# Hypergraph stage: feature rows brought to the edges by broadcasting transfers, blend factor in PSUM, neighbouring steps at other turns

## The chip, the core and the metric

The program runs on one core of one Trainium2 chip, in one launch. The metric is the device time of a whole execution in microseconds, and the lower the better. The engines are TensorE (PE, matrix products into PSUM), VectorE (DVE), ScalarE (ACT), GpSimd (POOL) and SyncE (SP, which here only issues transfers). They run side by side, each works through its own program in order, and they meet by semaphores. All data is float32.

## The reference, cut to what matters

The model has four stages, each followed by `x = layernorm(x + stage(x))`: a hypergraph attention, a multi-head attention over the graph, a causal stage and a Chebyshev convolution. Only the first is touched. With B = 8, N = 1024 nodes, E = 64 edges and 64 features:

```python
h = x @ W                                               # (B, N, 64)
s = leaky_relu(h @ a_node, 0.2)
alpha = softmax(where(H.T > 0, s[:, None, :], NEG), axis=-1)
agg = einsum('ben,bnf->bef', alpha, h)                  # one row for each edge
beta = sigmoid((h @ a_gn)[:, None, :] + (agg @ a_ge)[:, :, None])      # (B, E, N)
all_he = elu(beta[..., None] * h[:, None, :, :] + (1.0 - beta[..., None]) * agg[:, :, None, :])
industry = einsum('nm,bmf->bnf', adj / deg, x @ W_ind)
coefs1 = softmax(where(H > 0, attn_scores(elu(agg))[:, None, :], NEG), axis=-1)
g = einsum('bne,benf->bnf', coefs1, all_he)
pair = stack([industry, g], axis=2)
coefs2 = softmax(attn_scores(pair), axis=-1)            # attn_scores: tanh(f @ fcW + fcb) @ av
out = einsum('bnk,bnkf->bnf', coefs2, pair)
```

The array `all_he` has 8 x 64 x 1024 x 64 elements, and it is formed feature by feature.

## The kernel before, in words

`hypergraph_attention` takes the batch in four pairs of elements. Partitions 0 to 63 (`lane(0)`) hold the 64 edges of the pair's first element and partitions 64 to 127 (`lane(1)`) those of the second; the 1024 nodes lie along the free side. Each pair has 64 turns, one for each feature f. In a turn:

- PE, `spread(turn)` (L535 to L547): four products with `pick`, a constant of ones that has been laid out so that row f of `hT` (h transposed, features on partitions, `hT[p % 2][k]`) comes to all 64 edge partitions of its element, into the PSUM tile `ps_c`. The wait ahead of it is for the shift before it, since there is one `ps_c`.
- DVE, `shift(turn)` (L909 to L918): `shifted = (ps_c - agg[:, f]) * beta`, issued two turns ahead, into a ring of three tiles.
- ACT (L737, L740): a Relu of `shifted + agg[:, f]` into `reluv` and an Exp of it into the one PSUM tile `ps_e`.
- DVE (L942): `elu1 = min(ps_e, 1) + reluv`, in a ring of two.
- POOL (L333): `weighted = elu1 * coef`, in a ring of eight.
- PE, `add_four` (L550): every four turns, and 7 or 9 turns behind, the sums over the edges into `ps_g`, for each half of the nodes.

The engines also carry smaller steps between the turns, at fixed turn numbers `i` from 0 to 63. `setup_at(p + 1, i)` makes what the next pair needs: scores and softmax over nodes, `agg`, h transposed (`keep_h`, turns 26 and 34), the edge coefficients `coef` (copied at 46 and 48), the blend factor `beta` (tanh on ACT at 50 and 52, then `0.5 * t + 0.5` on POOL at 52) and the rows `ind_rows` (54 and 56). `convolve_at(p, i)` makes the neighbourhood mean `indT` of the pair at hand, in 16 products over turns 0 to 18 in `ps_b`. `post_at(p - 1, i)` finishes the pair before: `keep_sum` at turn 3 (`gT`, L867), the tanhs of the second attention (22 to 28 and 36 to 42), differences of shares (30 to 32, 44 to 46), `blend` (L872, 32 and 46), turning back to rows (`turn_back`, PE, 51 and 55), `add_x` (L881, 49 and 53), and the layer norm (54 to 61). Pair 0's setup runs ahead of the loop, and pair 3's finish behind it.

The order on each engine is thus written out by hand. On PE, `spread(turn)` comes first in a turn, then `add_four`, setup, convolution, post. SP loads the adjacency and x, stores the transposed adjacency, and then waits for pair after pair to load x again and store y.

Ahead of the loop DVE writes the constants (L803 to L807): `perm`, `pick` (64 x 64 x 64, in two copies), `perm_half`, and last `agg_gate`, whose semaphore `h_consts` PE's first scores (L362) wait for.

Of the kernel before, what the change touches and what calls it, by code (L numbers as in the profile page):

```python
# [12 lines left out]
P = 128  # L13
# [56 lines left out]
def hypergraph_attention(nc, bank, io, adjT_dram, flag, x_in, x_out):  # L70

    ctx = ExitStack()
    with ctx:
        def sb(name, shape, dt=F32):
            return ctx.enter_context(nc.sbuf_tensor(name, shape, dt))

        def halves(name):
            return [sb(f"{name}{k}", [P, N]) for k in range(2)]
# [4 lines left out]
        pick = sb("h_pick", [P, C, EDGES])  # L83
# [25 lines left out]
        logits = z_pair[:, 0:2, :].rearrange("p a n -> p (a n)")  # L109
        h_rows = z_pair[:, 2:4, :].rearrange("p a (t n) -> p (a t) n", n=P)  # L110
# [30 lines left out]
        odd, diagonals, unused = shifted[1], shifted[2], reluv[0]  # L141
# [37 lines left out]
        def feature(i):  # L179
# [8 lines left out]
        e = events(bank, " ".join(f"a_loaded{t}" for t in range(NT)) + " h_w_loaded h_H_loaded h_zeroed h_ident_ready h_w_zeroed h_ones_ready h_half_ready h_c_zeroed "  # L188
# [9 lines left out]
                         "h_spread_ready h_shift_ready h_relu_ready h_exp_ready h_elu_ready h_w_ready h_added")  # L198
# [29 lines left out]
        with nc.Block() as block:  # L228

            @block.sync  # L230
            def _(sp):
# [39 lines left out]
            def _(pool):  # L271
# [5 lines left out]
                nc.gpsimd.memset(agg_diag[:, :], 0.0).then_inc(e["h_half_ready"], 1)  # L277
                nc.gpsimd.memset(collect[:, :, :], 0.0).then_inc(e["h_c_zeroed"], 1)
# [7 lines left out]
                def setup_at(s, i):  # L286
# [8 lines left out]
                    if i == 52:  # L295
# [1931 lines left out]
```

## Time and profile before

| | |
|---|---|
| median of 3 runs | 3097.53 us (3097.07 to 3100.36) |
| profiled execution | 3097.98 us, span 3096.2 us |
| hypergraph stage in it | from 0 to about 880 us |
| its loop, first shift to last elu | 85.4 to 836.8 us |
| DVE busy over the span | 2413.5 us (78%) |
| PE, ACT, POOL busy over the span | 86%, 65%, 65% |

The page of the profile gives busy times and groups of instructions by line and tile. `L917` is line 917 of the kernel. "Idle before" is how long the engine stood still ahead of such instructions, and the arrow names the one whose semaphore came last. PEclk is the granted clock of TensorE, in tenths or hundredths of full speed (1.00 is 2.4 GHz, 0.50 is 1.2 GHz). A timeline lists instructions by start time from the start of the span. Busy time of an instruction can overlap the start of the next on the same engine by some 0.1 us. A float32 matmul is two instructions in the trace.

### The profile page before, as it was taken

To read this page: it belongs to the slowest core of one execution; us is meant where nothing else is said; L and a number is where in the kernel's file an instruction comes from. 1 tells how busy PE (TensorE), PEld (TensorE's weight loads), DVE (VectorE), ACT (ScalarE), POOL (GpSimd) and SP (SyncE) were. 2 spreads that over 40 slices of the span, in tenths; PEclk is the share of its full clock that TensorE was granted. 3 is DMA by queue.
4 is the path that set the end of the run, shared out by engine and by line. 5 is a ranking of instruction groups with operands and counts; after the bars stand their busy time and mean duration, and the time that the engine had idled before them with its cause. 6 is when DMAs were issued, how large, how long until landed. Compare 5 with 4: busy or idle time off the path is not lost. (4 is left out here: it accounts for less than half of the span.)

```text
span 3096.2 us, 66367 instructions
## 1 busy us (share of the span) xinstructions
PE 2672.9 (86%) x27587; PEld 1201.2 (39%) x27587; DVE 2413.5 (78%) x2730; ACT 2002.8 (65%) x2747; POOL 2011.7 (65%) x1476
## 2 busy tenths in 40 slices
PE   5878878878659999999999999999999759599997
PEld 3212222211124444444444444444444347374443
DVE  5798988989749898999889998999989411331998
ACT  3788887878637887888878878788888411220110
POOL 0688888888737778878778787887878523300000
PEclk7989999999879999999999999999999879699999
DMA  4000000000040020020200202002010130400000
GB/s 133 8 1 8 1 11 4 8 8 8 14 106 2 2 30 8 2 40 2 39 2 2 39 2 39 2 2 39 2 22 2 22 92 1 117 8 1 4 11 14
DMA packets 178949, 66.35 MB, mean 21 GB/s; under 512 B 165074, under 2 KB 174546, under 8 KB 178642
## 3 DMA queue, kind: packets, MB, share of 16 engines
q1 hardware_dynamic: 177058, 61.83, 9.9%
q8 instruction: 221, 3.62, 0.5%
q14 instruction: 86, 0.70, 0.1%
q10 hardware_dynamic: 1584, 0.20, 0.0%
HBM read 47.33 MB, written 14.68 MB: 20 GB/s over the span
## 5 line engine op out<-in xcount | busy, mean ns | idle before, releaser
L1528 DVE CUSTOM_DVE_ANT_0 g_tile<-g_ps_s,g_fence 128x1024 f32<-128x1024 f32 x576 | 705.3, 1225 | 164.1 <-PE g_ps_s L1162 95.4
L1540 DVE STREAM_TRANSPOSE g_turned<-g_tile 128x1024 f32<-128x1024 f32 x576 | 714.4, 1240 | 2.0 <-POOL g_tile L1465 1.5
L1319 ACT ACTIVATE g_tile<-g_tile,g_least 128x1024 f32<-128x1024 f32 x576 | 658.8, 1145 | 74.1 <-DVE g_least L1528 74.1
L1465 POOL TENSOR_TENSOR g_tile<-g_tile,g_row_inv 128x1024 f32<-128x1024 f32 x360 | 682.9, 1897 | 28.2
L333 POOL TENSOR_TENSOR h_weighted<-h_elu,h_coef 128x1024 f32<-128x1024 f32 x256 | 605.8, 2373 | 114.5 <-DVE h_elu L942 102.9
L1162 PE MATMUL g_ps_s<-g_x_fold,g_query 64*128 64x512 f32 x2048 | 567.7, 639 | 11.3 <-DVE g_least L1528 10.2
L1194 PE MATMUL g_ps_m<-g_turned,g_x_value 32*64 32x256 f32 x16384 | 525.1, 383 | 22.0 <-issue 18.1
L1459 POOL TENSOR_TENSOR g_row_inv<-g_row_sum,g_minus_one 128x1 f32<-128x1 f32 x576 | 322.1, 560 | 285.7 <-ACT g_tile L1319 284.0
L1194 PEld LDWEIGHTS g_ps_m<-g_turned,g_x_value 32*64 32x64 f32 x16384 | 343.5, 131 | 305.9 <-issue 264.0
L546 PE MATMUL h_ps_c<-h_hT,h_pick 64*64 64x512 f32 x2048 | 290.3, 638 | 148.7 <-DVE h_shifted L917 148.4
L917 DVE SCALAR_TENSOR_TENSOR h_shifted<-h_ps_c,h_agg,h_beta 128x1024 f32<-128x1024 f32 x256 | 327.4, 1279 | 53.6 <-PE h_ps_c L546 45.5
L740 ACT ACTIVATE h_ps_e<-h_shifted,h_agg 128x1024 f32<-128x1024 f32 x256 | 285.4, 1115 | 73.6 <-DVE h_elu L942 72.9
L737 ACT ACTIVATE h_reluv<-h_shifted,h_agg 128x1024 f32<-128x1024 f32 x256 | 293.6, 1147 | 60.6 <-DVE h_shifted L917 54.2
L942 DVE SCALAR_TENSOR_TENSOR h_elu<-h_ps_e,h_reluv 128x1024 f32<-128x1024 f32 x256 | 312.6, 1221 | 22.3 <-ACT h_ps_e L740 7.0
L1162 PEld LDWEIGHTS g_ps_s<-g_x_fold,g_query 64*128 64x128 f32 x2048 | 167.5, 187 | 246.2 <-issue 203.1
L1326 ACT ACTIVATE g_tile<-g_tile,g_row_inv 128x1024 f32<-128x1024 f32 x216 | 246.6, 1142 | 21.9 <-POOL g_row_inv L1459 18.0
L1954 POOL TENSOR_TENSOR k_rstd<-k_var,k_minus_half 128x8 f32<-128x8 f32 x8 | 13.1, 1638 | 366.6 <-DVE k_var L2159 366.6
L2059 PE MATMUL k_ps_a<-k_pool_w,k_gT 128*128 128x512 f32 x512 | 230.3, 593 | 0.0
L546 PEld LDWEIGHTS h_ps_c<-h_hT,h_pick 64*64 64x64 f32 x2048 | 54.2, 134 | 359.0 <-DVE h_shifted L917 334.8
L1335 ACT ACTIVATE g_mixed<-g_ps_m 128x512 f32<-128x512 f32 x144 | 78.2, 595 | 178.2 <-PE g_ps_m L1194 178.2
L557 PE MATMUL h_ps_g<-h_weighted,h_collect 128*32 128x512 f32 x1024 | 148.2, 655 | 8.5 <-POOL h_weighted L333 8.5
L1493 POOL TENSOR_TENSOR g_below<-g_below,g_cat 128x1024 f32<-128x1024 f32 x63 | 149.7, 2377 | 0.0
(343 smaller groups left out, 3118.7 us busy)
## 6 DMA issues: line engine op xcount, KB each, us to landing
g_x_value<-x SPq DMA_DIRECT2D x32, 256.0 KB, 6.2
g_h_value<-g_hidden SPq DMA_DIRECT2D x32, 256.0 KB, 5.8
h_weighted<-in_adj SPq DMA_DIRECT2D x8, 512.0 KB, 10.2
adjT<-h_adjT SPq DMA_DIRECT2D x8, 512.0 KB, 5.8
g_graph<-in_adj SPq DMA_DIRECT2D x8, 512.0 KB, 7.7
c_adjT<-adjT SPq DMA_DIRECT2D x1, 4096.0 KB, 14.0
k_adjT<-adjT SPq DMA_DIRECT2D x1, 4096.0 KB, 16.2
h_x_rows<-in_x SPq DMA_DIRECT2D x10, 256.0 KB, 3.8
```

The lines of the kernel that those rows point to most:

```text
L333: nc.gpsimd.tensor_tensor(weighted[turn % (2 * QUADS)][:, :], elu1[turn % 2][:, :], coef[p % 2][:, :], ALU.mult).then_inc(e["h_w_ready"], 1)
L546: mm = nc.tensor.matmul(ps_c[lane(k), half_cols(m)], pick[lane(m), feature(turn), :], hT[p % 2][k][lane(m), :], start=True, stop=True, til ...
L737: nc.scalar.activation(reluv[turn % 2][:, :], shifted[turn % 3][:, :], ACT.Relu, bias=at).then_inc(e["h_relu_ready"], 1)
L917: nc.vector.scalar_tensor_tensor(shifted[turn % 3][:, :], ps_c[:, :], agg[p % 2][:, feature(turn):feature(turn) + 1], beta[p % 2][:, :], A ...
L942: nc.vector.scalar_tensor_tensor(elu1[turn % 2][:, :], ps_e[:, :], 1.0, reluv[turn % 2][:, :], ALU.min, ALU.add).then_inc(e["h_elu_ready"], 1)
L1162: mm = nc.tensor.matmul(ps_s[n % 2][:, r * HN:(r + 1) * HN], query[index(u) % 2][half, i * P:(i + 1) * P], score_rhs(u)[half, :], start=Tr ...
L1194: mm = nc.tensor.matmul(ps_m[k * C:(k + 1) * C, g, 0:NT * ROWS], value(u)[rows, m, :], turned[index(u) % 2][rows, m, :, :].rearrange("p t ...
L1319: nc.scalar.activation(tile[k][:, :], tile[k][:, :], ACT.Exp, bias=least[k][:, :], scale=-1.0, accum_out=row_sum[k][:, :]).then_inc(e["g_p ...
L1459: nc.gpsimd.tensor_tensor(row_inv[k][:, :], row_sum[k][:, :], minus_one[:, :], ALU.pow).then_inc(e["g_inverted"], 1)
L1465: nc.gpsimd.tensor_tensor(tile[k][:, :], tile[k][:, :], row_inv[k][:, :].broadcast_to([P, N]), ALU.mult).then_inc(e["g_scaled_pool"], 1)
L1528: nc.vector.tensor_tensor_reduce(out=tile[k][:, :], in0=ps_s[n % 2][:, :], in1=fence[:, i, :], scale=1.0, scalar=-LOWEST, op0=ALU.add, op1 ...
L1540: nc.vector.transpose(turned[index(u) % 2][:, :, i, :], tile[n % SLOTS][:, :].rearrange("p (m n) -> p m n", n=ROWS)).then_inc(e["g_turned" ...
```

## The change

- `spread` leaves PE and becomes SP's: for each turn and each k, one transfer reads the row of feature f (4 KiB) from a DRAM tensor `h_projected` and writes it to the 64 partitions of its element, straight into the tile `shifted[turn % 8]`. The ring has eight tiles with a semaphore each. A transfer for turn t waits until the Exp of turn t - 8 is done. `hT` is no longer kept in SBUF for the loop: ACT writes it to `kept`, and SP stores it to DRAM (turns 36 and 44 of SP's program, which runs ahead).
- The shift works in place on the tile, and its second operand is the blend factor in `ps_c`, which is free now. ACT writes `0.5 * t + 0.5` there at turn 62, in place of POOL's step at 52. There is one `beta` tile instead of two.
- `pick` and its two copies are gone. `logits` and `h_rows` have tiles of their own.
- Steps at other turns: coef 50 and 52, gate 54 and 56, industry rows 58 and 60; the convolution in 16 single products, eight at turns 0 to 10 in `ps_b`, eight at 36 to 47 in `ps_a`; tanhs at 13 to 19 and 29 to 35, differences one at a time at 21 to 25 and 37 to 43; the turn back in four pieces at 48, 49, 53, 55; blends at 25 and 44, `add_x` at 48 and 54, means at 55, variances at 61.
- SP's loads of x and stores of y now stand between the transfers of the turns.

```diff
-        pick = sb("h_pick", [P, C, EDGES])
-        logits = z_pair[:, 0:2, :].rearrange("p a n -> p (a n)")
+        logits = sb("h_logits", [P, N])
-        shifted = [sb(f"h_shifted{k}", [P, N]) for k in range(3)]
+        shifted = [sb(f"h_shifted{k}", [P, N]) for k in range(RING)]
...
+                def spread(turn):
+
+                    p, i = divmod(turn, C)
+                    if i == 0:
+                        sp.wait_ge(e["h_kept_stored"], 64 * (p + 1))
+                    if turn == RING - 2:
+                        sp.wait_ge(e["a_counted"], NT)
+                        sp.wait_ge(e["h_deg_ready"], 1)
+                    if turn >= RING:
+                        sp.wait_ge(e["h_exp_ready"], turn - RING + 1)
+                    for k in range(2):
+                        sp.dma_start(shifted[turn % RING][lane(k), :], h_dram[p, k, feature(turn), :].partition_broadcast(EDGES)).then_inc(e[f"h_spread{turn % RING}"], 16)
...
+                for turn in range(TURNS):
+                    p, i = divmod(turn, C)
+                    spread(turn)
+                    if i == 12 and p >= 2:
+                        store_y(p - 2)
+                    if i == 16 and p + 2 < PAIRS:
+                        sp.wait_ge(e["h_xT_ready"], 2 * (p + 2))
+                        load_x(p + 2)
+                    if i == 36 and p < LAST:
+                        store_h(p + 1, 0)
+                    if i == 44 and p < LAST:
+                        store_h(p + 1, 1)
+                    if i == 46 and p >= 1:
+                        sp.wait_ge(e["h_zp_ready"], 8 * p)
+                        sp.wait_ge(e["h_gap_ready"], p)
+                        load_again(p - 1)
...
-                CONVOLVED = {0: 1, 2: 1, 3: 2, 4: 1, 6: 1, 7: 2, 11: 2, 12: 1, 14: 1, 15: 2, 16: 1, 18: 1}
+                CONVOLVED = (0, 1, 2, 5, 6, 7, 9, 10, 36, 38, 40, 42, 44, 45, 46, 47)
...
-                DIFFERENCES = {30: (0, 0, 1), 31: (0, 1, 2), 32: (0, 3, 1), 44: (1, 0, 1), 45: (1, 1, 2), 46: (1, 3, 1)}
+                HIDDEN = (13, 15, 17, 19, 29, 31, 33, 35)
+                DIFFERENCES = (21, 23, 24, 25, 37, 39, 41, 43)
+                TURNED_BACK = (48, 49, 53, 55)
...
-                def spread(turn):
...
-                    for m in range(2):
-                        for k in range(2):
-                            mm = nc.tensor.matmul(ps_c[lane(k), half_cols(m)], pick[lane(m), feature(turn), :], hT[p % 2][k][lane(m), :],
-                                                  start=True, stop=True, tile_position=(m * C, k * C))
-                    mm.then_inc(e["h_spread_ready"], 1)
...
+                    if i == 62:
+                        if s >= 1:
+                            act.wait_ge(e["h_shift_ready"], s * C)
+                        act.wait_ge(e["h_gate_tanh"], 2 * (s + 1))
...
+                        nc.scalar.activation(ps_c[:, :], beta[:, :], ACT.Identity, bias=one_half[:, :], scale=0.5).then_inc(e["h_beta_ready"], 1)
...
-                    dve.wait_ge(e["h_spread_ready"], turn + 1)
-                    if turn >= 3:
-                        dve.wait_ge(e["h_exp_ready"], turn - 2)
+                    here = shifted[turn % RING][:, :]
+                    dve.wait_ge(e[f"h_spread{turn % RING}"], 32 * (turn // RING + 1))
...
-                    nc.vector.scalar_tensor_tensor(shifted[turn % 3][:, :], ps_c[:, :], agg[p % 2][:, feature(turn):feature(turn) + 1], beta[p % 2][:, :],
+                    nc.vector.scalar_tensor_tensor(here, here, agg[p % 2][:, feature(turn):feature(turn) + 1], ps_c[:, :],
                                                    ALU.subtract, ALU.mult).then_inc(e["h_shift_ready"], 1)
```

## Rows read from the trace of the kernel before

**Rows 1.** Page, costliest groups: busy us, mean ns | idle before, releaser.
```profile
L333 POOL TENSOR_TENSOR h_weighted<-h_elu,h_coef 128x1024 f32<-128x1024 f32 x256 | 605.8, 2373 | 114.5 <-DVE h_elu L942 102.9
...
L546 PE MATMUL h_ps_c<-h_hT,h_pick 64*64 64x512 f32 x2048 | 290.3, 638 | 148.7 <-DVE h_shifted L917 148.4
...
L917 DVE SCALAR_TENSOR_TENSOR h_shifted<-h_ps_c,h_agg,h_beta 128x1024 f32<-128x1024 f32 x256 | 327.4, 1279 | 53.6 <-PE h_ps_c L546 45.5
```

**Rows 2.** Timeline, turns in which nobody is late: start us, us, what.
```profile
89.13 1.21 DVE L942 SCALAR_TENSOR_TENSOR h_elu<-h_ps_e,h_reluv 128x1024 f32<-128x1024 f32 x1
...
90.38 1.12 ACT L740 ACTIVATE h_ps_e<-h_shifted,h_agg 128x1024 f32<-128x1024 f32 x1
...
91.63 1.21 DVE L942 SCALAR_TENSOR_TENSOR h_elu<-h_ps_e,h_reluv 128x1024 f32<-128x1024 f32 x1
```

**Rows 3.** Timeline, DVE: first shift, turn 3's L867, last elu.
```profile
85.43 1.28 DVE L917 SCALAR_TENSOR_TENSOR h_shifted<-h_ps_c,h_agg,h_beta 128x1024 f32<-128x1024 f32 x1 [1.67 <-PE h_ps_c L546]
...
285.76 1.22 DVE L867 TENSOR_SCALAR h_gT<-h_ps_g 128x1024 f32<-128x1024 f32 x1
...
477.18 1.21 DVE L867 TENSOR_SCALAR h_gT<-h_ps_g 128x1024 f32<-128x1024 f32 x1
...
668.53 1.21 DVE L867 TENSOR_SCALAR h_gT<-h_ps_g 128x1024 f32<-128x1024 f32 x1
...
835.60 1.23 DVE L942 SCALAR_TENSOR_TENSOR h_elu<-h_ps_e,h_reluv 128x1024 f32<-128x1024 f32 x1 [1.66 <-POOL h_weighted L333]
```

**Rows 4.** Who waited for whom, 286 to 477 us: us, times, longest.
```profile
DVE h_shifted L917 <- PE h_ps_c L546: 10.1, 12, 1.5
...
DVE h_y_rows L881 <- PE h_ps_b L504: 3.2, 2, 1.7
...
DVE h_elu L942 <- POOL h_weighted L333: 2.2, 2, 1.8
...
DVE h_elu L942 <- ACT h_ps_e L740: 1.9, 7, 0.6
```

**Rows 5.** The same view, 85.4 to 286 us and 668.5 to 837 us.
```profile
DVE h_shifted L917 <- PE h_ps_c L546: 20.9, 23, 2.5
...
DVE h_shifted L917 <- PE h_ps_c L546: 5.1, 4, 1.5
```

**Rows 6.** Timeline, SP's queue: two transfer issues.
```profile
90.97 0.99 SPq L234 DMA_DIRECT2D h_x_rows<-in_x  x2
```

**Rows 7.** Stretches: busy us of PE, PEld, DVE, ACT, POOL; PEclk, DMA share, GB/s.
```profile
883.00:884.00 1.00, 0.00 (x0) 0.00 (x0) 0.00 (x0) 0.00 (x0) 0.00 (x0) 0.50 0.67 193
...
884.00:885.00 1.00, 0.00 (x0) 0.00 (x0) 0.00 (x0) 0.00 (x0) 0.00 (x0) 0.50 0.98 222
...
891.00:893.00 2.00, 2.00 (x11) 2.00 (x11) 0.69 (x1) 0.00 (x0) 0.00 (x0) 0.50 1.26 142
```

**Rows 8.** DMA issues: count, KB each, median us to landing.
```profile
c_b_row<-in_L_gnn_b SPq DMA_DIRECT2D x2, 32.0 KB, 2.7
...
c_b<-in_L_gnn_b SPq DMA_DIRECT2D x4, 0.2 KB, 2.3
```

**Rows 9.** Timeline, DVE: two elus with a copy of ACT between.
```profile
236.54 1.22 DVE L942 SCALAR_TENSOR_TENSOR h_elu<-h_ps_e,h_reluv 128x1024 f32<-128x1024 f32 x1
...
239.19 1.22 DVE L942 SCALAR_TENSOR_TENSOR h_elu<-h_ps_e,h_reluv 128x1024 f32<-128x1024 f32 x1 [0.23 <-ACT h_ps_e L740]
```

**Rows 10.** Timeline, setup of the first pair and start of the loop.
```profile
28.74 1.03 ACT L629 ACTIVATE h_adjT<-h_ps_g 128x1024 f32<-128x1024 f32 x1
...
29.32 2.29 DVE L804 COPY h_pick<-h_ident 64x4096 f32<-64x4096 f32 x1
...
32.09 2.04 PE L362 MATMUL h_ps_a<-h_xT,h_spread 128*128 128x512 f32 x2 [5.01 <-DVE h_agg_gate L807]
...
37.34 1.19 PE L363 MATMUL h_ps_b<-h_fenceT,h_ident 128*128 128x512 f32 x2
...
83.18 0.60 ACT L688 ACTIVATE h_ind_rows<-h_ps_b 128x512 f32<-128x512 f32 x1 [2.16 <-PE h_ps_b L369]
```

More of the change, by code:

```diff
@@ L127, in hypergraph_attention @@
         coef_rows = alphaT[:, :, :].rearrange("p t (k e) -> p t k e", k=2)
-        hT = [[sb(f"h_hT{a}{k}", [P, HN]) for k in range(2)] for a in range(2)]
+        kept = [sb(f"h_kept{k}", [P, HN]) for k in range(2)]
         agg = [sb(f"h_agg{a}", [P, C]) for a in range(2)]
-        beta, coef, indT = halves("h_beta"), halves("h_coef"), halves("h_indT")
-        shifted = [sb(f"h_shifted{k}", [P, N]) for k in range(3)]
+        beta = sb("h_beta", [P, N])
+        coef, indT = halves("h_coef"), halves("h_indT")
+        shifted = [sb(f"h_shifted{k}", [P, N]) for k in range(RING)]
+        one_half = sb("h_one_half", [P, 1])
         reluv = halves("h_reluv")
@@ L467, in degrees @@
                     mm.then_inc(e["h_deg_ready"], 1)
-                CONVOLVED = {0: 1, 2: 1, 3: 2, 4: 1, 6: 1, 7: 2, 11: 2, 12: 1, 14: 1, 15: 2, 16: 1, 18: 1}
+                CONVOLVED = (0, 1, 2, 5, 6, 7, 9, 10, 36, 38, 40, 42, 44, 45, 46, 47)
                 def convolve_at(p, i):
-                    first = sum(n for at, n in CONVOLVED.items() if at < i)
-                    for step in range(first, first + CONVOLVED.get(i, 0)):
-                        h, t = divmod(step, NT)
-                        if step == 0:
+                    if i in CONVOLVED:
+                        h, t = divmod(CONVOLVED.index(i), NT)
+                        if h == 0 and t == 0:
                             pe.wait_ge(e["h_irows_copied"], 2 * (p + 1))
@@ L479, in convolve_at @@
                                 pe.wait_ge(e["h_y_ready"], 2 * (p - 1))
-                        if step == NT:
-                            pe.wait_ge(e["h_ind_copied"], 2 * p + 1)
-                        mm = nc.tensor.matmul(ps_b[:, :], ind_rows[:, t, :], adjT[:, t, half_cols(h)], start=(t == 0), stop=(t == NT - 1))
+                        if h == 1 and t == 0 and p < LAST:
+                            pe.wait_ge(e["h_hT_copied"], 2 * (p + 2))
+                        mm = nc.tensor.matmul(convolved(h)[:, :], ind_rows[:, t, :], adjT[:, t, half_cols(h)], start=(t == 0), stop=(t == NT - 1))
                         if t == NT - 1:
@@ L497, in difference, with turn_back @@
                         mm.then_inc(e["h_d_ready"], 1)
-                def turn_back(r, h):
-                    for t in range(NT // 2):
+                def turn_back(r, h, first, count):
+                    for t in range(first, first + count):
                         at = (h * NT // 2 + t) * P
@@ L581, in _ @@
                     p, i = divmod(turn, C)
-                    spread(turn)
                     for m in range(2):
@@ L736, in _ @@
                         act.wait_ge(e["h_elu_ready"], turn - 1)
-                    nc.scalar.activation(reluv[turn % 2][:, :], shifted[turn % 3][:, :], ACT.Relu, bias=at).then_inc(e["h_relu_ready"], 1)
+                    nc.scalar.activation(reluv[turn % 2][:, :], shifted[turn % RING][:, :], ACT.Relu, bias=at).then_inc(e["h_relu_ready"], 1)
                     if turn >= 1:
                         act.wait_ge(e["h_elu_ready"], turn)
-                    nc.scalar.activation(ps_e[:, :], shifted[turn % 3][:, :], ACT.Exp, bias=at).then_inc(e["h_exp_ready"], 1)
+                    nc.scalar.activation(ps_e[:, :], shifted[turn % RING][:, :], ACT.Exp, bias=at).then_inc(e["h_exp_ready"], 1)
                     if p < LAST:
@@ L2195, in adjacency_network @@
     with ExitStack() as ctx:
[L2196 removed]
+        bank = [ctx.enter_context(nc.semaphore(f"signal{i}")) for i in range(112)]
         weighted = ctx.enter_context(nc.sbuf_tensor("weighted", [P, 1], I32))
```

176 lines of the change are left out of this document (91 added, 85 removed).

## The prediction, made before the result was known

> **What bounds the kernel now.** The page comes first: of the five stages only the hypergraph stage is touched, and its costliest groups are the 256 turns of its loop [rows 1]. Each turn has one subtraction and multiplication on DVE (L917, the "shift", 1.28 us), a Relu and an Exp on ACT, a second DVE operation (L942, the "elu"), and a product on POOL (L333, 2.37 us). A timeline of turns in which nobody is late gives the period [rows 2]: elu 1.21 us, Exp 1.12 us, next elu, 89.13 to 91.63 = 2.50 us. The Exp may start only when the elu before it has read the one PSUM tile `ps_e`; and elu + shift + two starts fill DVE for the same 2.50 us. So two rings of 2.50 us coincide, with POOL 0.13 us behind them. 256 x 2.50 = 640 us; the loop runs from the first shift at 85.43 to the last elu's end at 836.8, 751.4 us. Where is the rest? By the marks that DVE leaves in turn 3 of each pair [rows 3] a middle pair takes 191.4 us, 31.4 over 160. About half of it is DVE's own side steps for the pairs before and behind. The waits of that stretch name the other half [rows 4]: DVE waited for PE's spreading matmuls 10.1 us in 12 places, for PE's turn back (y_rows) 3.2 in 2, for POOL 2.2, for ACT 1.9. The first pair lost 20.9 us to the spreading in 23 places, the last one 5.1 in 4 [rows 5]. The spreading is short in itself. It is late because PE works in order: spread(turn) stands behind convolutions and the setup of the next pair and may start only after the shift before it has emptied `ps_c`.
>
> **Part 1: rows by transfers.** 1024 matmuls (2048 PE instructions, [rows 1]) and DVE's wait for them go. A middle pair's 12 waits were counted from the end of the last operation, where a good turn also has about 0.09 us, so they are worth 10.1 - 12 x 0.09 = 9.0 us; the first pair's 20.9 - 2.1 = 18.8; the last one's 4.7. The price is 512 transfers of 256 KiB, 0.524 MB a turn. Two transfer issues took 0.99 us of SP's queue [rows 6], under 2.5. SP issues turn t when Exp t-8 is done, and DVE wants it at turn t-2, six turns or 15 us later; single transfers of 256 KB landed in some 3 to 6 us. So latency is hidden; what decides is the rate. A loop of 714 us (below) wants 134.2 MB / 714 us = 188 GB/s, with another 2 MB a pair of x, y and the stored h on top. Stretches bound the rate [rows 7]: 222 GB/s while two 256 KB transfers to 64 partitions each ran (512-byte pieces), 142 while 256-byte pieces went to 32 partitions. The new transfers have 64 partitions and 4 KiB pieces, so the first is nearest: 0.524 / 222 = 2.36 us a turn, 151 us a pair, plus some 9 us for the 2 MB. 160 is under 184, so it is hidden, by a small margin, and I take 0 (0 to far above; rival A). That 64 readers share one DRAM row is seen only in small: a broadcast of 256 bytes to 128 partitions landed in 2.7 us against 2.3 for a 0.2 KB load [rows 8], 32 KB in 0.4 us, 80 GB/s or more from one spot. A row of 4 KiB is 16 such spots.
>
> The Trainium skill, "SBUF — State Buffer", section "Door 1: The DMA port swizzle", says that partitions 0 to 63 reach only 8 of the 16 DMA ports, 196 GB/s at 1 MiB, and that two such transfers to the two halves serialize. By that figure alone a turn's transfers would take an estimated 2.67 us. The row's 222 GB/s agrees within 13%.
>
> **Part 2: blend factor in PSUM.** The shift keeps one SBUF and one PSUM input, swapped; I take 1.28 us again, 0 (0 to 0.07 a turn, the difference to L942's 1.21 in [rows 2]; a shorter one gains nothing, for the Exp ring stays at 2.50). POOL loses one operation a pair, ACT gets one at turn 62, about 1.0 us from start to start, as its Exp of the same size [rows 2] less the overlap with the next. There DVE's first shift of the next pair waits for it: Exp end + 1.0 against elu end at Exp + 1.35. Just hidden.
>
> **Part 3: what ACT then shows.** A side step of ACT delays the next Relu and so the Exp ring. A turn with a 512-column copy ran 2.65 us instead of 2.50 (elu starts 236.54 to 239.19) [rows 9]. From that I estimate that ACT has 0.40 us spare in a turn and shows what is over (a copy costs it half an Exp, 0.5; a tanh 0.6; an Exp 1.1), unless DVE has a side step in the same turn. After the change a middle pair has 12 copies (0.1 each), 7 tanhs or the like (0.2), turn 13 with an Exp and a tanh (1.35), turn 60 with a copy and the square (1.1), and turn 62 (0.6): 5.7 us. About 2.1 of this is visible before already; 3.6 was under the PE waits. The first pair exposes some 3, the last about 0.5.
>
> **Part 4: moved steps.** PE no longer waits for every shift; it is held by `add_four`, which waits for POOL's products 3 turns back. It is 2 to 4 turns ahead of DVE. The turn back is split and finished at 49 and 55 against DVE's 48 and 54. At 55 PE waits for product 51, then needs under 2 us; DVE wants it after elu 54. So the 3.2 us go (3.0 over the usual gap) in each of the three pairs that have the step. The convolution's second half moves to turns 36 to 47 with `ps_a`, which is free between the copies of h at 34 and coef at 50. POOL's chain variance, power, product moves by one turn and keeps its 2.2 us. SP's stores and loads stand between spreads; each wait is on a step that ACT at turn t-8 has behind it.
>
> **Part 5: setup.** DVE no longer writes `pick`: two copies of 2.28 us on the chain, as PE's first scores waited 5.0 us for the memset behind them [rows 10]. PE could start at about 27.3 instead of 32.09. Its clock had fallen by then: the two first matmul instructions took 2.04 us, the last two 1.19. Without the pause the four pairs take some 3.9 instead of 6.4 us. ACT is busy with the adjacency until 29.8 (28.74 + 1.03), so the last scores are there near 31.2 instead of 38.53: 4.7 us (clock low) to 7.3, I take 6.5. The loop's first shift waited for PE at 85.43, and now for ACT's blend factor (the copy before it ends at 83.18 + 0.60, then about 1.1): 0.5 more (0 to 1).
>
> **Sum.** First pair 18.8 - 3 = 15.8, middle ones 2 x (9.0 + 3.0 - 3.6) = 16.8, last 4.7 + 3.0 - 0.5 = 7.2: 39.8. A count from below (turns at 2.50, side steps, ACT, POOL) gives 36 for the same. I take 37, a loop of 714 us, and 7 for setup: 44. The profiled execution took 3097.98 us (span 3096.2), the median of the runs is 3097.53, so the two are taken as one: 3098 - 44 = 3054.
>
> **Rivals.**
> - A, slower: the transfers become the bound. Break-even is where 256 turns of them last as long as the old loop and the setup's gain, 134.2 MB / 758 us = 177 GB/s. For it speaks the 142 GB/s row, and the shared source row; against it the 4 KiB pieces and 222. At 142 a turn takes 3.69 us, the loop 945, the kernel about 3285; at 170, 3.08 us, 789, and 3129.
> - B, nearly bound: the same two transfers ran at 193 GB/s in the stretch before [rows 7], 2.72 us a turn; with 9 us a pair that is 183 us, and a delay of the queue then shows where turns run at 2.50. Four pairs near 183: the loop 730, the kernel 3070; with ring stalls up to 3080. The Trainium skill's page named above is the rule that would do this.
> - C, PE's clock: PE loses the 290 us of L546 [rows 1] out of 751, and where it paused it was granted 0.50 [rows 7]. Matmuls at half speed (2.04 against 1.19, [rows 10]) make keep_sum (turn 3) and the aggregate (turn 20) late by about 1 us each, and cost setup its 2.5: 6 + 3 = 9, so 3063.
> - D, no change: the gain of the spreading is taken up by ACT, POOL and moved steps, one of which waits about 2 us in every eighth turn. Against it: POOL was idle for 114.5 us before L333 [rows 1], 15% of the loop. 3094.
>
> **Chances.** Forecast 0.55 (3044 to 3062), C 0.12, B 0.13, D 0.05, A 0.15. The range of 3044 to 3080 holds the first three, 0.80; the likeliest case's own range stands beside it. The unknown shift (0.07 x 256 = 18 us) lies inside. A measurement tells some 0.2%, 6 us, from no change. Faster 0.80, within 0.05, slower 0.15.
>
> **What would show it.** Right: no DVE wait for a spreading transfer after the first turns; a middle pair of 183 us between the L867 marks; L917 at 1.28 us; the waits of y_rows gone; PE's first scores near 27.3; a share of the DMA engines of 0.6 to 0.95 in the loop at 185 to 200 GB/s. Wrong: idle time of L917 put down to the transfers, growing through a pair (A, B); PE at a clock of 0.5 with DVE waiting for ps_g or ps_a (C); ACT waiting for PE (D); or a shift of another length.

## The result, and the profile after

The median of the kernel before was 3098.95 us (3097.07 to 3107.03, 4 runs), that of the changed one 3048.03 us (3046.71 to 3049.28, 4 runs): the ratio on record is 0.9819, interval [0.9806, 0.9831]. On the 3097.53 us shown above that is 3041.5 us (3037.4 to 3045.2). The forecast was 3054 and its range began at 3044: the sign and most of the mechanism were right, the gain was bigger than the working allowed, by a small margin. The two medians alone would give 0.9836 and 3046.6 us; the record does not show where the ratio differs from them. The profiled execution took 3049.23 us against 3097.98 (span 3047.4 against 3096.2), 48.8 us less.

The page's groups of the changed kernel (busy us, mean ns | idle before and releaser), answering to [rows 1]:

```profile
L379 POOL TENSOR_TENSOR h_weighted<-h_elu,h_coef 128x1024 f32<-128x1024 f32 x256 | 602.8, 2364 | 83.9 <-DVE h_elu L983 75.6
L983 DVE SCALAR_TENSOR_TENSOR h_elu<-h_ps_e,h_reluv 128x1024 f32<-128x1024 f32 x256 | 313.0, 1223 | 39.0 <-ACT h_ps_e L783 13.1
...
L590 PE MATMUL h_ps_g<-h_weighted,h_collect 128*32 128x512 f32 x1024 | 192.5, 845 | 163.2 <-POOL h_weighted L379 163.2
L958 DVE SCALAR_TENSOR_TENSOR h_shifted<-h_shifted,h_agg,h_ps_c 128x1024 f32<-128x1024 f32 x256 | 325.4, 1271 | 1.2 <-ACT h_ps_c L726 1.2
...
h_shifted<-h_projected SPq DMA_DIRECT2D x512, 256.0 KB, 4.1
```

The shift (L958) sat idle 1.2 us in 256 turns where it had sat idle 53.6, and the one wait left is the first, for the blend factor. A transfer landed 4.1 us after its issue. The DVE timeline has the marks that answer to [rows 3]; the last line is the last elu:

```profile
81.19 2.47 DVE L958 SCALAR_TENSOR_TENSOR h_shifted<-h_shifted,h_agg,h_ps_c 128x1024 f32<-128x1024 f32 x2 [1.25 <-ACT h_ps_c L726]
...
266.04 1.22 DVE L909 TENSOR_SCALAR h_gT<-h_ps_g 128x1024 f32<-128x1024 f32 x1
...
447.40 1.22 DVE L909 TENSOR_SCALAR h_gT<-h_ps_g 128x1024 f32<-128x1024 f32 x1 [1.17 <-PE h_ps_g L590]
...
627.45 1.22 DVE L909 TENSOR_SCALAR h_gT<-h_ps_g 128x1024 f32<-128x1024 f32 x1
...
783.92 1.22 DVE L983 SCALAR_TENSOR_TENSOR h_elu<-h_ps_e,h_reluv 128x1024 f32<-128x1024 f32 x1 [1.28 <-ACT h_ps_e L783]
```

| piece | before | after | gain | forecast |
|---|---|---|---|---|
| first shift at | 85.43 | 81.19 | 4.2 | 7 |
| to the first mark | 200.3 | 184.85 | 15.5 | 15.8 |
| two middle pairs | 191.4, 191.35 | 181.4, 180.05 | 10.1, 11.3 | 8.4 each |
| last mark to last elu's end | 168.3 | 157.7 | 10.6 | 7.2 |
| loop | 751.4 | 703.95 | 47.5 | 39.8, taken as 37 |

Who waited for whom on DVE, 266 to 447 us (us, times, longest), answering to [rows 4]:

```profile
DVE h_elu L983 <- POOL h_weighted L379: 3.9, 4, 1.8
DVE h_elu L983 <- ACT h_ps_e L783: 3.1, 11, 1.1
```

The waits for the spreading and for y_rows are gone; POOL's and ACT's grew. The stretches of the four pieces (busy us of PE, PEld, DVE, ACT, POOL; granted clock, DMA share, GB/s):

```profile
81.00:266.00 185.00, 108.87 (x406) 33.27 (x405) 175.41 (x161) 164.46 (x162) 162.66 (x70) 0.69 0.76 197
266.00:447.00 181.00, 115.65 (x449) 37.31 (x447) 169.21 (x161) 159.02 (x164) 163.41 (x71) 0.77 0.78 196
447.00:627.00 180.00, 113.92 (x447) 36.30 (x443) 168.66 (x160) 156.13 (x158) 161.63 (x71) 0.77 0.74 194
627.00:785.00 158.00, 86.19 (x326) 23.52 (x326) 149.34 (x130) 138.11 (x130) 146.69 (x64) 0.73 0.76 186
```

The transfers move 186 to 197 GB/s at a share of 0.74 to 0.78. PE's mean granted clock fell to 0.69 to 0.77 (before: 0.93 to 0.98). DVE is busy 169 of 181 us in a middle pair (before: 169 of 191), so little more than its own work is left there.

### The profile page after: what moved, and what is told of

The parts are those of the page before. It is cut to its first block and busy times, and to the rows that moved or that the text cites. A ratio compares the mean times of both kernels' runs of the same rounds, so it can differ in the third digit from the quotient of the medians.

```text
span 3047.4 us, 62556 instructions
## 1 busy us (share of the span) xinstructions
PE 2499.4 (82%) x25539; PEld 1177.2 (39%) x25539; DVE 2406.8 (79%) x2728; ACT 2004.6 (66%) x2751; POOL 2003.6 (66%) x1473
## 5 line engine op out<-in xcount | busy, mean ns | idle before, releaser
L983 DVE SCALAR_TENSOR_TENSOR h_elu<-h_ps_e,h_reluv 128x1024 f32<-128x1024 f32 x256 | 313.0, 1223 | 39.0 <-ACT h_ps_e L783 13.1
L590 PE MATMUL h_ps_g<-h_weighted,h_collect 128*32 128x512 f32 x1024 | 192.5, 845 | 163.2 <-POOL h_weighted L379 163.2
L958 DVE SCALAR_TENSOR_TENSOR h_shifted<-h_shifted,h_agg,h_ps_c 128x1024 f32<-128x1024 f32 x256 | 325.4, 1271 | 1.2 <-ACT h_ps_c L726 1.2
L780 ACT ACTIVATE h_reluv<-h_shifted,h_agg 128x1024 f32<-128x1024 f32 x256 | 293.5, 1146 | 10.1 <-DVE h_shifted L958 1.5
L1995 POOL TENSOR_TENSOR k_rstd<-k_var,k_minus_half 128x8 f32<-128x8 f32 x8 | 13.1, 1638 | 367.2 <-DVE k_var L2200 367.2
L2137 ACT ACTIVATE k_gT<-k_ps_b 128x256 f32<-128x256 f32 x64 | 24.5, 382 | 175.4 <-PE k_ps_b L2090 175.4
L2211 DVE TENSOR_TENSOR k_probs<-k_ps_a,k_embed 128x1024 f32<-128x1024 f32 x64 | 78.1, 1220 | 68.2 <-PE k_ps_a L2100 68.0
## 6 DMA issues: line engine op xcount, KB each, us to landing
h_weighted<-in_adj SPq DMA_DIRECT2D x8, 512.0 KB, 10.1
```

The source lines that it names most:

```text
L780: nc.scalar.activation(reluv[turn % 2][:, :], shifted[turn % RING][:, :], ACT.Relu, bias=at).then_inc(e["h_relu_ready"], 1)
L958: nc.vector.scalar_tensor_tensor(here, here, agg[p % 2][:, feature(turn):feature(turn) + 1], ps_c[:, :], ALU.subtract, ALU.mult).then_inc( ...
L983: nc.vector.scalar_tensor_tensor(elu1[turn % 2][:, :], ps_e[:, :], 1.0, reluv[turn % 2][:, :], ALU.min, ALU.add).then_inc(e["h_elu_ready"], 1)
```

## The experiments

Each is the changed kernel with one edit unless it says otherwise. The first shift and the loop (first shift to the end of the last elu) are from each run's timeline; the ratio, as the record has it, is to the kernel before, measured beside it.

| run | first shift | loop | kernel, median | ratio |
|---|---|---|---|---|
| changed kernel | 81.19 | 703.95 | 3048.03 | 0.9819 [0.9806, 0.9831] |
| control (e9) | 77.00 | 704.1 | 3047.64 | 0.9824 [0.9808, 0.9839] |
| e1 old places | 79.43 | 711.6 | 3053.81 | 0.9843 [0.9824, 0.9862] |
| e11 turn back whole | 79.43 | 713.9 | 3059.53 | 0.9863 [0.9843, 0.9883] |
| e5 transfers doubled | 82.00 | 1102.6 | 3452.8 | one run |
| e12 ring of 4 | 80.79 | 706.4 | 3050.43 | 0.9825 [0.9808, 0.9842] |
| e6 blend factor in SBUF | 78.55 | about 889 | 3235.58 | 1.0423 [1.0395, 1.0451] |
| e7 PE load | 80.04 | 703.4 | 3048.40 | 0.9824 [0.9796, 0.9851] |
| e2 selection table kept | 85.30 | 704.2 | 3055.85 | 0.9856 [0.9834, 0.9878] |
| e3 setup kept warm | 72.75 | 702.8 | 3041.01 | 0.9801 [0.9783, 0.9818] |
| e8 ACT copies | 78.54 | 706.6 | 3050.49 | 0.9830 [0.9808, 0.9852] |
| e13 ACT tanhs | 79.30 | 705.85 | 3055.30 | 0.9849 [0.9824, 0.9874] |
| e14 ACT wide copies | 80.15 | 719.6 | 3068.18 | 0.9890 [0.9866, 0.9915] |
| e4 three elu tiles | 78.69 | 697.2 | 3047.65 | 0.9818 [0.9796, 0.9840] |
| e10 warm and three tiles | 72.80 | 697.2 | 3041.75 | 0.9797 [0.9783, 0.9812] |
| e15 the same and two ACT moves | 73.16 | 697.5 | 3035.80 | 0.9789 [0.9773, 0.9806] |

The loop is the sharp measure: twice the same program gave 703.95 and 704.1. The totals are not: the attention stage behind it, which no kernel here touches, lasted (first to last g_tile start) from 1569.5 us before and 1570.1 after to 1577.7 in the control, 1581.9 in e4 and 1583.7 in e12. So causes are read from the loop.

### The control (e9)

> The changed kernel itself once more, on the chip of the next three runs. In the traces of five variants the attention stage behind this one, which no variant touches, lasted from 1570 to 1582 us, so totals differ by up to 12 us with nothing changed. Both theories: loop 704 within 1, first shift between 78.5 and 81.2, kernel 3045 to 3055.

The loop came as expected, the first shift at 77.0 us, earlier than expected. Between these two executions of one program the setup differs by PE's clock. Stretches of the changed kernel's profile (columns as above):

```profile
32.00:36.00 4.00, 2.68 (x15) 2.49 (x16) 3.86 (x15) 1.72 (x3) 0.00 (x0) 0.77 1.04 266
36.00:44.00 8.00, 5.85 (x25) 4.78 (x25) 1.24 (x2) 1.79 (x3) 0.00 (x0) 0.50 0.01 2
```

and of the control:

```profile
32.00:36.00 4.00, 2.32 (x16) 1.94 (x16) 3.89 (x14) 1.93 (x4) 0.00 (x0) 1.00 1.06 261
36.00:44.00 8.00, 4.61 (x35) 4.00 (x36) 3.82 (x10) 1.59 (x3) 0.00 (x0) 1.00 0.02 3
```

At 0.50 (1.2 GHz) the aggregate's 16 matmuls took 3.71 us, at 1.00 (2.4 GHz) 2.05; with the row products and turns that makes 3.4 us by the transpose behind it (46.09 against 42.72). Against the one trace of before (85.43) the setup thus gained 4.2 or 8.4 us. These two are near the ends of what was seen: in the twelve executions that neither keep the selection table nor add fillers the first shift came at 77.0 to 82.0 us, on the mean at 79.6, a gain of 5.8. From 36 to 44 us the granted clock was 0.50 in six of them, 0.79 in four and 1.00 in two.

### Does it work only with the moved steps? (e1, e11)

```diff
-CONVOLVED = (0, 1, 2, 5, 6, 7, 9, 10, 36, 38, ...)                 # e1
+CONVOLVED = {0: 1, 2: 1, 3: 2, 4: 1, 6: 1, 7: 2, 11: 2, ...}
...
-if i in TURNED_BACK:                                               # e11
...
-    turn_back(r, h, 2 * part, 2)
+if i == 51 or i == 55:
...
+    turn_back(r, h, 0, NT // 2)
...
-if i == 48:
+if i == 49:
     add_x(r, 0)
+if i == 53:
+    add_x(r, 1)
```

> The changed kernel with its transfers, its ring of eight and its blend factor in PSUM, but with every other step of the loop on the turn where it stood before (convolution at 0 to 18 in ps_b, hidden at 22 to 28 and 36 to 42, differences at 30 to 32 and 44 to 46, the turn back whole at 51 and 55, coef, gates and indicator rows at 46 to 56, POOL at 54, 60, 61). Theory (the transfers alone free PE, so that PE is early wherever its steps stand): within 4 us of the changed kernel, 3047 to 3052, no DVE wait for y_rows. Rival (Part 4 of the prediction: the moved steps carried the y_rows part, 3.0 us in each of three pairs): about 3057, with y_rows waits of some 3 us a pair back. Rival 2: the double steps on ACT (a tanh beside a copy in turns 26 and 46) show, about 1 us a middle pair more waiting for ACT.

> The changed kernel with one move undone: the turn back to rows is whole again, PE's half of it in turns 51 and 55, its readers on DVE in turns 49, 53 and 54; all else as changed. The kernel with all places undone had a loop of 711.6 instead of 704 and y_rows waits of 3.5, 4.7 and 1.9 us in its last three stretches. Theory (the turn back is what the moved places were worth): y_rows waits of 3 to 5 us a pair, loop 710 to 712. Rival (the other places, convolution and hidden, carried it): y_rows waits under 1, loop 704 to 706.

With the old places the loop was 711.6: the transfers, with their ring and the blend factor in PSUM, gain 39.8 of the 47.5 us and the moved steps 7.7. The waits for y_rows came back (3.5, 4.7 and 1.9 us in the last three pieces), as the first rival said; the theory that PE is early wherever its steps stand fell. With only the turn back undone the loop was 713.9, more than the 710 to 712 expected and 9.8 us over the control. So the split of the turn back carries more than the whole share of the moves, and the other moves together cost about 2 us. They show in DVE's waits for POOL over the loop: 4.9 us in 4 places in e1, where all steps stand in their old places, 9.7 in 12 in e11 and 8.6 in 9 in the control. A stretch of e11's DVE timeline:

```profile
393.70 0.69 DVE L922 TENSOR_TENSOR h_y_rows<-h_ps_b,h_gT 128x512 f32<-128x512 f32 x1 [0.90 <-PE h_ps_b L551]
...
406.80 0.69 DVE L922 TENSOR_TENSOR h_y_rows<-h_ps_b,h_gT 128x512 f32<-128x512 f32 x1 [2.51 <-PE h_ps_b L551]
```

### How much room have the transfers? (e5, e12)

```diff
-RING = 8
+RING = 6
...
+    for k in range(2):   # a second time, into spare tiles
+        sp.dma_start(extra[turn % 3][lane(k), :], h_dram[...]...)
```

> The changed kernel with each turn's two transfers issued a second time, into three spare tiles that nobody reads, and with a ring of six tiles in place of eight for want of room; 1.049 MB a turn instead of 0.524. It measures the rate at which such transfers can run at all. Forecast's figure (222 GB/s): 4.72 us a turn, loop about 1209, kernel about 3555. Rival A/B's figures: 193 GB/s gives 5.43 us a turn and 3740; 177 GB/s, the break-even point of rival A, 5.92 us and 3860. A rate well above 222 would make them shorter than 4.7.

> The changed kernel with a ring of four tiles for the transferred rows instead of eight, so that a transfer is issued about two turns (5 us, and the elu of 1.2) before its shift instead of six. By the prediction's working (a pair of transfers takes 2.36 us and single ones land in 3 to 6 us) two turns just hide it: loop 704 to 708, a few DVE waits for transfers where SP's stores and loads stand between. Rival (latency under load, as in the doubled run's 12.4 us, decides and the eight were needed): waits for transfers in many turns, loop 730 or more, kernel 3075 or more.

In e5 the transfers are the bound, and the loop was shorter than any of the expected figures: 1102.6 us / 256 = 4.31 us a turn, 1.049 MB / 4.31 us = 243 GB/s. The page's rows of e5, and one stretch of it:

```profile
L963 DVE SCALAR_TENSOR_TENSOR h_shifted<-h_shifted,h_agg,h_ps_c 128x1024 f32<-128x1024 f32 x256 | 327.6, 1280 | 435.6 <-DMA h_shifted<-h_projected 434.3
...
h_shifted<-h_projected SPq DMA_DIRECT2D x512, 256.0 KB, 12.4
```

```profile
800.00:1000.00 200.00, 82.38 (x270) 23.53 (x270) 114.88 (x100) 108.06 (x103) 113.35 (x49) 0.64 1.04 240
```

So one turn's pair could run in 2.16 us where a turn lasts 2.5 and more, and the 222 of [rows 7] was the right row, a little low. The Trainium skill, "SBUF — State Buffer", section "Door 1: The DMA port swizzle", gives 196 GB/s for a transfer of 1 MiB to partitions 0 to 63 and about 218 GB/s as the most for very large ones. On the same page, the section "Can I just issue two DMAs to hit both halves?" says that two transfers to the two halves serialize. This case's 243 GB/s with both halves in flight goes over both, and the measurement decides. Latency hardly matters either: with four tiles in place of eight DVE waited for transfers in 6 turns:

```profile
  DMA h_shifted<-h_projected: 3.4, 6
```

and the loop was 2.3 us longer than the control's, as expected.

### The blend factor's place (e6)

```diff
-nc.scalar.activation(ps_c[:, :], beta[:, :], ACT.Identity, ...)
+nc.scalar.activation(factor[:, :], beta[:, :], ACT.Identity, ...)
...
-scalar_tensor_tensor(here, here, agg..., ps_c[:, :], ...)
+scalar_tensor_tensor(here, here, agg..., factor[:, :], ...)
```

> The changed kernel with the blend factor kept in an SBUF tile in place of ps_c, so that the shift has two SBUF inputs. Theory (a DVE operation with two SBUF inputs stands in the way of POOL, as POOL's operations of 2.81 and 2.75 us beside one in the setup against 1.90 suggest): the shift itself stays at 1.27 us or gets longer, POOL's product goes from 2.36 to between 2.9 and 3.6 us, and the loop from 704 to between 740 and 920 us. Rival (PSUM was only chosen for room or order): loop 704, kernel 3048, product 2.36.

One tile in SBUF instead of PSUM costs 185 us of loop and makes the kernel 4.2% slower than before. The page's rows of e6:

```profile
L380 POOL TENSOR_TENSOR h_weighted<-h_elu,h_coef 128x1024 f32<-128x1024 f32 x256 | 836.5, 3301 | 32.0 <-DVE h_elu L984 29.5
...
L959 DVE SCALAR_TENSOR_TENSOR h_shifted<-h_shifted,h_agg,h_factor 128x1024 f32<-128x1024 f32 x256 | 542.9, 2121 | 1.4 <-ACT h_factor L727 1.3
```

The shift itself is as short as ever when POOL is idle or starts after it, and grows when it meets a product that is under way. Its timeline at the loop's start (start, us), POOL's first product beginning at 83.44:

```profile
78.55 2.48 DVE L959 SCALAR_TENSOR_TENSOR h_shifted<-h_shifted,h_agg,h_factor 128x1024 f32<-128x1024 f32 x2 [1.27 <-ACT h_factor L727]
...
83.28 1.28 DVE L959 SCALAR_TENSOR_TENSOR h_shifted<-h_shifted,h_agg,h_factor 128x1024 f32<-128x1024 f32 x1
...
88.91 2.24 DVE L959 SCALAR_TENSOR_TENSOR h_shifted<-h_shifted,h_agg,h_factor 128x1024 f32<-128x1024 f32 x1
91.07 1.21 DVE L984 SCALAR_TENSOR_TENSOR h_elu<-h_ps_e,h_reluv 128x1024 f32<-128x1024 f32 x1
...
94.37 1.21 DVE L984 SCALAR_TENSOR_TENSOR h_elu<-h_ps_e,h_reluv 128x1024 f32<-128x1024 f32 x1
```

Two shifts took 2.48 us together and the third 1.28, then one took 2.24; the shortest product was 2.33 us, the mean 3.30. The Trainium skill, "SBUF — State Buffer", section "Who interferes with whom", has DVE and GpSimd share one pair of SBUF ports under an exclusive lock, which a DVE operation with two SBUF inputs needs. The trace agrees in that both grew by about 0.9 us on the mean. If the two never overlapped, a turn would take 1.28 + 2.33 = 3.61 us; the elus that start at 91.07 and 94.37 us are 3.30 apart, so here they did overlap in part.

### PE's work or PE's wait? (e7)

```diff
+if turn >= 10 and not 4 <= i <= 9:
+    for g in range(QUADS):   # adds zeros to the open sum
+        nc.tensor.matmul(ps_g[g * QUAD:(g + 1) * QUAD, half_cols(turn % 2)], nothing[:, :], adjT[:, g, half_cols(0)], start=False, stop=False, ...)
```

> The changed kernel with four matmuls of 128x512 added to PE in 54 of 64 turns, which add zeros to the sum that is open in ps_g and wait for nothing: about the work that the spreading was, without its wait for the shift. Theory (PE was late for its wait on the shift in order, not for its work): granted clock in the loop back to 0.9 or more, loop 702 to 706, no DVE wait for PE beyond 1 us, kernel 3046 to 3050. Rival (PE's work in order made its results late): DVE waits for ps_b or ps_g come back, 3 to 6 us a pair, loop 715 to 728, kernel 3060 to 3072.

The loop was 703.4 us, with no wait of DVE for PE in it, as expected. The second piece of e7:

```profile
266.00:447.00 181.00, 149.98 (x915) 43.87 (x915) 169.80 (x162) 159.12 (x162) 163.84 (x71) 0.96 0.73 196
```

PE is as busy as in the kernel before (150 of 181 us against 157 of 191) and its clock is back at 0.96, and nothing of that work reaches the loop. So PE's amount of work was not what cost the time. What is left is the wait of spread(turn) for the shift, in one queue with convolutions and setup; no run keeps the products and takes that wait away, so this last step is argued and not shown. With the clock back the loop was only 0.6 to 0.7 us shorter than in the two executions of the changed kernel, with whatever the added work cost in it.

### The setup (e2, e3)

```diff
+for q in range(4):   # e2, for each half: what writing pick took
+    ins = nc.vector.tensor_copy(shifted[q][lane(k), :]..., ident[...]...)
...
+FILLER = {12: (1, 256), ..., 34: (5, 512), ..., 58: (1, 256)}   # e3
...
+    nc.tensor.matmul(ps_e[:, 0:FILLER[i][1]], ident[:, :], fenceT[:, 0:FILLER[i][1]], start=True, stop=True)
```

> The changed kernel with the writing of a selection table kept in the setup: eight DVE copies of 64x1024 in the place of the two removed ones of 64x4096 (about 4.6 us in sum), just ahead of the memset for which PE's first scores wait. Theory (those copies were on the chain, and what their removal gained was partly given back by PE's clock): PE's first scores 4.6 us later, near 32.1; the first shift only 3 to 4.5 us later (84.2 to 85.7 against 81.19), the kernel 3051 to 3053. Rival (as the prediction had it, pick's removal is worth 6.5): 3054 or more. Rival 2 (the copies are hidden): 3048.

> The changed kernel with filler matmuls into the idle bank ps_e between PE's steps of the first pair's setup (one of 256 or 512 columns in each gap, five of 512 in the gap of 7.7 us behind the second turn of h). Theory (PE fell to a granted clock of 0.50 because it paused, and the setup's chain runs through PE): the clock stays at 0.9 or more from 32 to 81 us; the row products, turns, aggregate (3.5 us) and behind 55 us the coefficient, gate and indicator steps (5.7 us) run at full speed, less some 2 us by which fillers stand in the way: first shift 5 to 7 us earlier, kernel 3041 to 3043. Rival: fillers in PE's order cost as much as the clock gives, or the clock stays low: 3046 to 3053.

With the copies kept, the scores began at 32.20 us and the first shift at 85.30, as before the change (32.09, 85.43): the whole gain of the setup comes from `pick`. Its size is 4.1 us by the changed kernel's trace, 8.3 by the control's. The second compares like with like: in e2 and before, as in the control, the aggregate's matmuls took 2.05 us. The total of e2, 3055.85, came out above the 3051 to 3053 that was expected from the changed kernel's trace. With fillers PE's clock stayed at 1.00 from 32 to 56 us and from 65 to 75, and the first shift came at 72.75, 8.4 us before the changed kernel's, 4.3 before the control's and 6.8 before the mean of the twelve. From e3's PE timeline:

```profile
65.98 1.12 PE L491 MATMUL h_ps_b<-h_xT,h_spread 128*128 128x512 f32 x2 [0.34 <-ACT h_beta L727]
```

against the changed kernel's

```profile
71.63 2.08 PE L491 MATMUL h_ps_b<-h_xT,h_spread 128*128 128x512 f32 x2 [0.78 <-ACT h_beta L718]
```

### What ACT's side steps show (e8, e13, e14)

```diff
+if i in (6, 10, 21, 23, 27, 32, 36, 39, 41, 49, 51, 57):
+    nc.scalar.activation(scratch[:, :], fenceT[:, half_cols(0)], ACT.Copy)   # e13: Tanh; e14: all 1024 columns
```

> The changed kernel with one ACT copy of 512 columns added in each of twelve turns of every pair (6, 10, 21, 23, 27, 32, 36, 39, 41, 49, 51, 57), 48 in all, which nobody reads: what a side step of ACT costs the loop. As the prediction took it (0.40 us spare in a turn, a copy costs 0.5): 0.1 each, 4.8 in sum, loop 709 and kernel 3053. Rival (more is spare, which would explain that the changed kernel shows less waiting for ACT than forecast): 0 to 0.05 each, loop 704 to 706. Rival 2 (ACT has nothing spare): 0.5 each, loop 728, kernel 3072.

> As the run with twelve added ACT copies of 512 columns a pair, with a Tanh in the place of each copy. In the changed kernel's trace ACT steps follow each other at 1.04 us (Relu), 1.04 (Exp), 0.48 (copy of 512) and 0.57 (tanh of 512), so a turn of 2.50 us has 0.42 spare. By that a tanh shows 0.15, 48 of them 7.2: loop 711. The forecast took 0.2 (9.6, loop 713.6). Rival (by the copies, which showed 0.054 each and not the forecast's 0.1, half of any excess is hidden by DVE's own side steps in neighbouring turns): 0.08 each, loop 708.

> The same with a copy of 1024 columns in each of the twelve turns of a pair: about 1.0 us of ACT from start to start against 0.42 spare. By that working it shows 0.58 each, 27.8 for 48, loop 732 and kernel 3076. Rival (what exceeds the spare time is caught up in the next turn, as ACT has 0.42 spare there too): only what is more than 0.84 shows, 0.16 each, 7.7, loop 712. The Exp of a turn may not start before the elu of the turn before it has read the one tile, so nothing can be caught up: this is what the run tells apart.

The wide copies cost 719.6 - 704.1 = 15.5 us, 0.32 each, neither the 0.58 of the one theory nor the 0.16 of the other; e8 came out between its first two theories, e13 under both of its own. The timeline of e14 shows why. ACT runs an added copy while DVE is at its own side steps, and then waits for DVE all the same. One of the places is turn 21:

```profile
316.50 1.04 ACT L790 ACTIVATE h_scratch<-h_fenceT 128x1024 f32<-128x1024 f32 x1
317.45 1.13 ACT L781 ACTIVATE h_reluv<-h_shifted,h_agg 128x1024 f32<-128x1024 f32 x1
319.74 1.12 ACT L784 ACTIVATE h_ps_e<-h_shifted,h_agg 128x1024 f32<-128x1024 f32 x1 [1.16 <-DVE h_elu L986]
```

Turn by turn against the control (starts of the elus), a wide copy makes the loop 0.51 us longer in 32 of the 48 places. In the other 16, each in the turn right behind a side step of DVE, it adds 0 to 0.1. The places change sides as DVE's steps do. The copies of turns 21, 23 and 32 show nothing in the first three pairs and 0.51 in the last, where DVE has no setup for a next pair. The copy of turn 49 shows 0.51 in the first pair alone, where there is no pair before to finish. Of the 16.3 us about 1.2 are given back at turn 9.

The small copies (0.62 us) and the tanhs (0.61) show 0.09 in the same 32 places and nothing in the rest, 2.5 and 1.75 us in sum after what turn 9 gives back and the scatter at turn 4. So the 0.1 that the forecast took for a copy was right where a copy shows. On these operands the tanh was no longer than the copy, so whether a tanh costs the forecast's 0.2 could not be tested.

### Is there more? (e4, e10, e15)

```diff
-elu1 = halves("h_elu1_")
+elu1 = [sb(f"h_elu1_{k}", [P, N]) for k in range(3)]
...
-HIDDEN = (13, 15, 17, ...)   # e15 alone
+HIDDEN = (11, 15, 17, ...)
-if i == 60: square(r)
+if i == 59: square(r)
```

> The changed kernel with three elu tiles instead of two, so that DVE may be three products ahead of POOL. Theory (after the change what is left of the waits is POOL's side steps, 8.7 us in 9 places by the trace of the changed kernel, and ACT's 13.1): the waits of elu for POOL go, 6 to 8 us, kernel 3040 to 3042. Rival (POOL is late on the mean and the third tile only moves the wait, or ACT is late in the same turns): under 2 us, 3046 to 3048.

> The changed kernel with the fillers of the setup and the third elu tile together. If the two gains are independent: first shift at 72 to 73, loop 697, the stage some 14 us shorter than in the changed kernel, and the kernel 3033 to 3036 where the control of this call is at 3048. Rival (the earlier loop or the warmer PE collides with something, or later stages give it back): 3040 or more.

> The changed kernel with the setup's fillers and the third elu tile, and two moves on ACT out of turns where two side steps met: the first hidden tanh from turn 13 (beside an Exp) to 11, the square from turn 60 (beside a copy) to 59. With two in one turn ACT shows about 1.2 and 0.65 us, apart about 0.8 and 0.2: some 0.9 less for each of three pairs. Loop 694 to 695 against 697.2 without the moves, first shift at 73, kernel 3036 to 3040. Rival (the moved step waits for PE at its new turn): loop 697 or more.

A third elu tile takes 6.8 us off the loop (697.2); of the elu's 8.7 us of waiting for POOL 1.4 are left. e4's total (3047.65) did not show the 6 to 8 us expected of it, as its attention stage was one of the longest (1581.9 us). The two gains add up where they can be seen: in e10 the loop ends at 770.0 us, against 781.1 in the control and 785.1 in the changed kernel. The total of e10, 3041.75, missed the expected 3033 to 3036 all the same and is no lower than e3's; in its trace the stages behind the hypergraph stage lasted 7.6 us longer than in the control's, no more than they differ among runs. In sum the two moves of e15 gained nothing (697.5). Each of the two middle pairs became 0.9 us shorter from turn 12 to 61, as expected. But the last pair lost 1.0, as the tanh at its new turn 11 shows 0.8 there, and 1.0 came at turn 4 of the third pair, where executions of one program differ too (by 0.5 and 0.7 between the changed kernel and the control). Its total of 3035.8 is the lowest, 0.9789 of the kernel before, with an interval that overlaps those of e3 and e10.

## Why the prediction was right or wrong

- **Part 1, rows by transfers: right, and the wait was undercounted.** There was no wait for a transfer, and 186 to 197 GB/s where 188 were wanted. The waits that the trace puts down to the spreading were 45.5 us in 49 places, net 41.1 (less 0.09 each, as in the prediction), against 41.5 in the sum. Four more belong to them, see below. Rivals A and B are out: the rate can be 243, and break-even was 177.
- **Part 2, the shift: right** at 1.27 us. Its margin was not seen: the range of 0 to 0.07 a turn held for the PSUM tile; in SBUF it would have been 0.85 for the shift and 0.94 for the product.
- **Part 3, ACT: the step that failed most.** The term was 10.7 us over the loop (3, 3.6 twice, 0.5). By the waits (net of the usual gap) ACT's grew from 7.0 us in 26 places to 13.1 in 36, net 5.2. The part named the exception, a side step of DVE, but its sum let each step of ACT show its excess over 0.40 us. In e14 a third of the places, those right behind a side step of DVE, showed next to nothing. How much of the miss is this, and how much the 0.2 us taken for a tanh, stays open.
- **POOL.** Part 4 said that POOL's waits stay; they grew from 6.1 to 8.7, net 2.2, and by e1, with 4.9, this came with the moved steps. PE's sum is waited for once, 1.1 net.
- **Part 4, moved steps: right for y_rows.** Those waits went, and e1 and e11 price the moves at 7.7 to 9.8 us where 9.0 stood.
- **A wait left out.** [rows 4] leave out a line of the same view, the shift's wait for ACT's Exp, and the sum put it at nothing without a reason. It is the last of the first five lines here, which are who waited for whom over the loop of the kernel before; the two behind them are for the loop of the changed kernel.

```profile
DVE h_shifted L917 <- PE h_ps_c L546: 45.5, 49, 2.9
DVE h_y_rows L881 <- PE h_ps_b L504: 9.8, 6, 1.7
DVE h_elu L942 <- ACT h_ps_e L740: 7.0, 26, 0.6
DVE h_elu L942 <- POOL h_weighted L333: 6.1, 5, 1.8
DVE h_shifted L917 <- ACT h_ps_e L740: 4.7, 4, 1.2
...
DVE h_elu L983 <- ACT h_ps_e L783: 13.1, 36, 1.3
DVE h_elu L983 <- POOL h_weighted L379: 8.7, 9, 1.8
```

The name in that line misleads. One of the four places in the kernel before:

```profile
404.64 1.09 PE L546 MATMUL h_ps_c<-h_hT,h_pick 64*64 64x512 f32 x8
404.67 1.12 ACT L740 ACTIVATE h_ps_e<-h_shifted,h_agg 128x1024 f32<-128x1024 f32 x1 [0.17 <-DVE h_elu L942]
...
405.80 1.28 DVE L917 SCALAR_TENSOR_TENSOR h_shifted<-h_ps_c,h_agg,h_beta 128x1024 f32<-128x1024 f32 x1 [1.17 <-ACT h_ps_e L740]
```

The shift of a turn needs the Exp of three turns before, which had ended at 400.76; the Exp that ends at 405.78 is a later one. The spreading ended at 405.73, 0.07 us ahead of the shift, and so it did in all four places. So these waits, net 4.3 us, were for the spreading too: 45.4 us net in 53 places where the sum had 41.5.

- **The sum.** Spreading 45.4 + y_rows 9.3 - ACT 5.2 - POOL 2.2 - PE's sum 1.1 = 46.2 of the 47.5 us measured. Against the 39.8 of the forecast the spreading makes 3.9 of the difference, the exposures 2.2 (8.5 where 10.7 stood) and y_rows 0.3; the 1.3 left are open. The cut from 39.8 to 37 took off another 2.8, for a count from below of which no row was given. With 47.5 in place of 37 and all else as it stood the forecast would have been 3043.5, beside the 3041.5 of the ratio.
- **Part 5, setup: right in mechanism.** Scores at 27.54 (27.3 forecast), the first row products 7.3 us earlier (32.63), all of it from `pick` (e2). From there the executions differ: 4.2 us at the first shift in the changed kernel's trace, 8.4 in the control's, 5.8 on the mean of twelve, where 7 stood.
- **Rival C:** the clock did fall in the loop, to 0.69 to 0.77, at a price of 0.6 to 0.7 us where the rival had 6 (e7). In the setup it cost the changed kernel's trace about what it said, 3.4 us.
- **Rival D** is out with the loop's 47.5 us.

Behind the loop, the stage's last y_rows instruction started 51.2 us earlier (875.3 to 824.1) and the next stage's first g_tile 51.8 earlier; the span is 48.8 us shorter. The difference of 3 us is within the scatter of the later stages.

## What to carry to other kernels

An in-order engine is late by what its instructions wait for, not by how busy it is: look for the short instruction whose wait holds the rest of the queue, and move that one to a resource that nothing else queues on. When an operand is freed from PSUM, ask which engine shares SBUF with its reader; here the place of one constant tile decided between 1.8% faster and 4.2% slower. When a stall goes, price what becomes visible by overlaying both engines' side steps turn by turn. Add up every wait of the stalled instruction, whatever releaser the profile names, and check in the code whether it needed that one. Don't trim a sum without a row.

## What was not expected of the hardware

- Two transfers to 64 partitions each, rows of 4 KiB read 64 times over, ran at 243 GB/s over a whole loop (240 at a DMA share of 1.04 in the stretch shown).
- A DVE operation with two SBUF inputs went from 1.28 to 2.24 us beside POOL's product, and the product from 2.33 at the shortest to 3.30 on the mean.
- The same program, run twice, had PE at 0.50 or at 1.00 in one stretch of 8 us, for 3.4 us of the chain, and an untouched stage of 1570 us lasted up to 14 us longer.
